# Graph layers on one core: moving the edge-feature loads of the second pass to another engine's DMA queue

## The edit

In the second pass ScalarE issues the edge-feature loads, from its own DMA queue: at every second step, behind the two copies `T_copy`, it loads the two groups that are used two and three steps later. SyncE issues the first two loads and then only fetches side tiles, a whole tile at a time, waiting only for the tile's numbers and for its buffer. In the first pass ScalarE's 32 packs of four rows, which it fetches over 28 steps, have their double packs at steps 4, 10, 16 and 22 instead of 7, 14, 21 and 28, so that the last step fetches one pack.

```diff
+LONG = (4, 10, 16, 22)
...
+        def load_pair(eng, i, r):
+            eng.dma_start(ea[:, r % R:r % R + 2, :, :].rearrange("p g j c -> p g (j c)"),
+                          ea_v[:, bass.ds(i * R + r, 2), :]).then_inc(s_ea[r % R // 2], 16)
...
@@ SyncE
-            def body(i, steps):
-                for k in steps:
-                    if k % 2 == 0 and not (isinstance(i, int) and i * R + k < R):
-                        sp.wait_ge(s_T, freed(i, k + 1, R))
-                        load_pair(i, k)
-                    which, part = k // (SPAN // 2), k % (SPAN // 2)
-                    if part == 0:
...
-                    fetch_rows(sp, SP, side_row2, which, part * 8, part * 8 + 8, kv_table, side2, s_fetched2)
+            def tile(n, which):
+                sp.wait_ge(s_number[which], n * 16 + (NUMBERED[which] + 16))
+                sp.sem_inc(s_tick, 1)
+                sp.wait_ge(s_spliced[which], n * BODY + SPLICED[which])
+                sp.sem_inc(s_tick, 1)
+                fetch_rows(sp, SP, side_row2, which, 0, P, kv_table, side2, s_fetched2)
...
+            with sp.Fori(0, BODIES - 1) as n:
+                tile(n, 0)
+                fetch_number(sp, side_row2, 0, n * SPAN + (SPAN + SPAN // 2 - 1), s_number)
+                tile(n, 1)
+                fetch_number(sp, side_row2, 1, n * SPAN + (2 * SPAN - 1), s_number)
+            tile(BODIES - 1, 0)
+            tile(BODIES - 1, 1)
+
+            for pair in range(3):
+                store_rows(pair * 8, pair * 8 + 8)
...
@@ ScalarE, first pass
-                        c0, c1 = ((at - 1) * 32) // 28, (at * 32) // 28
+                        c0, c1 = at - 1 + sum(at > n for n in LONG), at + sum(at >= n for n in LONG)
                         fetch_rows(act, ACTE, side_row, 2, c0 * 4, c1 * 4, x, side, s_fetched)
...
@@ ScalarE, second pass
+                def next_loads(r):
+                    g = i * R + r if isinstance(i, int) else R
+                    if r % 2 == 0 and 2 <= g <= FULL - 2:
+                        act.wait_ge(s_Te, ready(i, r - 1))
+                        if g < FULL - 2:
+                            load_pair(act, i, r + 2)
+                        else:
...
                     if live(r):
                         window(r)
                         T_copy(r)
+                        next_loads(r)
                     if live(r - 2):
                         copy_indices(act, i, r - 2, s_kvg, s_idx2)
                         exp(r - 2)
```

More of the change, by code:

```diff
@@ L283, in body_turn @@
             return (i + r // R) // BODY * BODY if isinstance(i, int) else i + r // SPAN * BODY
+        ea_v = edge_attr[0:FULL * GE, :].rearrange("(g p j) c -> p g (j c)", p=P, j=J)
+        def load_pair(eng, i, r):
+            eng.dma_start(ea[:, r % R:r % R + 2, :, :].rearrange("p g j c -> p g (j c)"),
+                          ea_v[:, bass.ds(i * R + r, 2), :]).then_inc(s_ea[r % R // 2], 16)
         def fetch_number(eng, row, which, group, done):
@@ L432, in _ @@
                     load_ends(c, s_ends)
[L434 to L438, removed]
             sp.wait_ge(s_bn, 1)
@@ L442, in _ @@
             fetch_number(sp, side_row2, 1, SPAN - 1, s_number)
-            load_pair(0, 0)
-            load_pair(0, 2)
+            load_pair(sp, 0, 0)
+            load_pair(sp, 0, 2)
             def store_table(i, k0, k1):
@@ L486, in _ @@
-            sp.wait_ge(s_kvtab, 16 * (NK + 1))
[L487 to L500, removed]
@@ L754, in T_copy @@
                     act.copy(stC[:, r % 2, :], bank[1][0:W, :]).then_inc(s_tc, 1)
+                def next_loads(r):
[5 more added lines that the diff above has]
+                        else:
+                            e0, whole = FULL * GE, TAIL // J
+                            act.dma_start(ea[0:whole, 2, :, :].rearrange("p j c -> p (j c)"),
+                                          edge_attr[e0:e0 + whole * J, :].rearrange("(p j) c -> p (j c)", j=J)
+                                          ).then_inc(s_single, 16)
+                            act.wait_ge(s_single, 32)
+                            act.dma_start(ea[whole:whole + 1, 2, 0:TAIL % J, :].rearrange("p j c -> p (j c)"),
+                                          edge_attr[e0 + whole * J:E, :].rearrange("(a j) c -> a (j c)", a=1)
+                                          ).then_inc(s_ea[1], 16)
                 def exp(r):
```

## What the kernel has to compute

```python
# layer 0: mean and max over the incoming edges, two linear branches, batch norm
agg_sum = segment_sum(x[src], dst);  h_mean = agg_sum / max(deg, 1)
out1 = batch_norm(x @ W_self1 + h_mean @ W_neigh1)
hp = relu(x @ W_pool + b_pool);      agg_max = segment_max(hp[src], dst)
out2 = batch_norm(x @ W_self2 + where(deg > 0, agg_max, 0) @ W_neigh2)
x = layernorm(x + leaky_relu(out1 + out2))
# layer 1: attention with edge features, 8 heads of 12
Q, K, V = x @ Wq + bq, x @ Wk + bk, x @ Wv + bv
Eh = edge_attr_96 @ We + be
score = exp(clip(sum_over_head(K[src] * Q[dst] / sqrt(12) * Eh), -5, 5))
x = layernorm(x + segment_sum(V[src] * score, dst) / (segment_sum(score, dst) + 1e-6))
```

## The kernel as it stood

| | |
|---|---|
| time, median of 3 runs | 4147.66 us (4146.75 to 4153.65) |
| the profiled execution | 4143.35 us, span 4141.6 us |
| PE (TensorE matmul) busy | 3824.6 us (92%) |
| POOL (GpSimd) busy | 3019.7 us (73%) |
| DVE (VectorE) busy | 2289.2 us (55%) |
| ACT (ScalarE) busy | 1495.4 us (36%) |
| chain of waits, by engine | SPq 30%, PE 29%, issue 21%, POOL 12%, DMA 4% |
| chain of waits, by line | SPq L296 19%, POOL L567 11%, SPq L292 9% |

### One profiled run, no edit

How to read it: one execution, slowest core, us unless ns; L and a number is a source line. 1 busy time by engine, 2 the same in 40 slices (tenths; PEclk the granted TensorE clock), 3 DMA queues, 4 the chain that set the end, 5 groups by cost and what they waited for, 6 DMA issues and landing times.

```text
span 4141.6 us, 125732 instructions
## 1 busy us (share of the span) xinstructions
PE 3824.6 (92%) x30300; PEld 3326.7 (80%) x30300; DVE 2289.2 (55%) x5932; ACT 1495.4 (36%) x4259; POOL 3019.7 (73%) x3185
## 2 busy tenths in 40 slices
PE   7989998999899899899799999999999999999998
PEld 6777787787787787787688888888888888888887
DVE  6555555555455455555645555555555555555676
ACT  3333333333333333333433333333333333333344
POOL 7777777777777777777367777677777777777776
PEclk9999999999999999999799999999999999999999
DMA  3222222222222212221144444444444444444444
GB/s 95 42 42 43 43 43 42 43 43 42 43 42 43 43 42 42 43 42 41 52 113 118 122 118 115 113 115 119 119 120 118 115 115 119 118 115 117 119 131 110
DMA packets 227529, 337.67 MB, mean 82 GB/s; under 512 B 89357, under 2 KB 175672, under 8 KB 226824
## 3 DMA queue, kind: packets, MB, share of 16 engines
q0 software_dynamic: 126688, 233.82, 23.1%
q1 hardware_dynamic: 95736, 96.07, 7.8%
q10 hardware_dynamic: 4400, 0.55, 0.1%
HBM read 322.97 MB, written 7.22 MB: 80 GB/s over the span
## 4 chain that ended last, share of the span: by engine, by line
SPq 30%; PE 29%; issue 21%; POOL 12%; DMA 4%; DVE 2%; ACTq 1%; ACT 1%; DVEq 0%; POOLq 0%
SPq L296 19%; POOL kvg L567 11%; SPq L292 9%; PE bank L1358 6%; PE bank L1369 5%; PE bank L1401 4%; PE bank L1418 4%; PE bank L1360 3%; DMA kvg<-in_x_dram,idx 2%; PE bank L1410 2%; SPq L437 2%; PE bank L1519 1%; PE bank L1538 1%; PE bank L1555 1%; PE bank L1528 1%
## 5 line engine op out<-in xcount | busy, mean ns | idle before, releaser
L567 POOL DMA_INDIRECT kvg<-kv_table,idx x1588 | 1503.6, 947 | 549.3 <-issue 418.1
L567 POOL DMA_INDIRECT kvg<-in_x_dram,idx x1577 | 1493.9, 947 | 497.4 <-issue 458.0
L898 DVE TENSOR_TENSOR_SCAN scan<-keepC,scan,bank 96x512 f32<-96x512 bf16 x403 | 514.1, 1276 | 457.0 <-PE bank L1369 425.0
L1358 PE MATMUL bank<-ident,kvg 128*96 128x128 f32 x3224 | 455.3, 287 | 147.7 <-DMA kvg<-in_x_dram,idx 67.3
L1188 DVE COPY qwin<-bank 64x96 f32<-64x96 f32 x403 | 100.6, 250 | 805.8 <-PE bank L1555 678.9
L1418 PEld LDWEIGHTS bank<-S,scanE 128*96 128x96 f32 x3224 | 339.0, 168 | 249.7 <-issue 239.2
L1358 PEld LDWEIGHTS bank<-ident,kvg 128*96 128x96 f32 x3224 | 393.9, 174 | 174.1 <-DMA kvg<-in_x_dram,idx 86.5
L654 ACT COPY scanE<-bank 128x384 f32<-128x384 f32 x403 | 192.7, 478 | 855.1 <-PE bank L1410 687.2
L1519 PE MATMUL bank<-ident,S 128*64 128x128 f32 x3224 | 469.7, 292 | 13.7 <-DVE S L881 13.5
L1538 PE MATMUL bank<-qwin,scan 64*128 64x96 f32 x3224 | 464.7, 285 | 0.0
L1369 PE MATMUL bank<-eaC,w_pool 97*96 97x512 f32 x806 | 447.8, 638 | 0.0
(11 more groups left out here) (172 smaller groups left out, 5193.6 us busy)
## 6 DMA issues: line engine op xcount, KB each, us to landing
ea<-in_edge_attr_dram SPq DMA_DIRECT2D x201, 384.0 KB
msg<-in_x_dram SPq DMA_DIRECT2D x3072, 0.4 KB
scanE<-kv_table SPq DMA_DIRECT2D x3072, 0.8 KB
kvg<-kv_table,idx POOLq DMA_INDIRECT x1588
kvg<-in_x_dram,idx POOLq DMA_INDIRECT x1577
msg<-in_x_dram ACTq DMA_DIRECT2D x1408, 0.4 KB
kv_table<-stage SPq DMA_DIRECT2D x6, 672.0 KB, 3.8
xN<-in_x_dram SPq DMA_DIRECT2D x6, 336.0 KB, 3.2
```

What stands on the lines that cost most here:

```text
L567: pool.indirect_dma_start(out=to[:, q, j, :], out_offset=None, in_=table, in_offset=bass.IndirectOffsetOnAxis(ap=idx[:, q, j:j + 1], axis= ...
L898: dve.tensor_tensor_scan(out=scan[:, r % 2, :], data0=keepC[:, r % 2, :], data1=bank[2 + r % 2][0:D, :], initial=scan[:, (r + 1) % 2, GE - ...
L1358: pe.matmul(bank[0][0:D, j:GE:J], xg[:, r % R, j, 0:D], ident[:, :], start=True, stop=True)
```

## Expected

The prediction took SyncE's queue to bound the second pass before the change and GpSimd's gathers after, as they already did the first: 4148 - 38 (second pass) - 4 (first pass) = 4106 us, range 4085 to 4135 us.

## Timing with the edit

The kernel needs nearly the same time, 0.39% less.

The changed kernel took 4127.26 us (median of 5 runs, 4122.82 to 4130.87) against 4147.66 us: ratio 0.9961, 95% interval 0.9948 to 0.9974, so 20 us or 0.4% less. Timed again, beside its two halves, it took 4137.05 us against 4142.61 us (0.9993, 0.9976 to 1.001). The second interval reaches past 1, so that timing alone shows no gain. The gain is small and it varies; the experiments go after both.

A forecast was written before the change was run, and what follows sets the result against it.

The forecast's parts named there:

- SyncE's queue holds the second pass, GpSimd's gathers come next, at 1.25 us each: Second pass: SyncE's queue sets the pace before the change; gathers lie just below, at 157.5 us for 126 a body.
- 155 us a body for SyncE before any wait: Second pass before the change: sixteen two-step pairs of four packs and one edge load, 9.67 us each, on SyncE's queue.
- A late edge load makes TensorE wait through a whole landing of about 4.1 us: Second pass before the change: when SyncE comes late, its load comes late and TensorE waits the whole landing, about 4.1 us.
- The edge loads fit on ScalarE: Second pass: a load starting after step r's copies is needed at r+2, some 6 us later; a 4.1 us landing fits.
- Of some 55 us in which GpSimd is held back in the second pass, 49 of them in the 1600 us, 38 come out: Second pass: at most 49 us in the profiled stretch, perhaps 55 in all, were recoverable; the forecast took 38.
- loop ends and the clock: Second pass: body ends and clock dips will still disturb GpSimd, the reason for taking 38 us of perhaps 55.
- 4 us from the first pass's short last step: First pass, already at GpSimd's pace: the shorter last step gives about 1 us a body at most, 4 us in all.
- The ScalarE issue is absorbed by idle time: Second pass: ScalarE, busy 36% of the span, gets a 0.40 us issue every second step, expected to fit its idle time.

## Review

### Why the prediction was right about the order of the engines and wrong about the size

The forecast was 4106 us: 38 us off the second pass and 4 us off the first. Measured were 20 us off, and 6 us when the same kernel was timed again, with an interval of the ratio (0.9976 to 1.001) that reaches past 1. The main cause: before the change SyncE's queue held the second pass at 162.4 us a body, and after it GpSimd's gathers hold it. At their own pitch of 1.25 us they would take 157.5 us a body, only a little less. They were kept from that pitch (1255 gathers in 1600 us make 160.6 us a body), as far as the traces show mostly by stretches in which TensorE ran at 1.2 instead of 2.4 GHz, called half clock here.

- *SyncE's queue holds the second pass, GpSimd's gathers come next, at 1.25 us each.* Right in the order. With 80 gathers left out the kernel before lost only 5 us (4139.2 against 4144.4 us), the changed kernel 70 us (4057.1 us). The sum behind it was short: it had 155 us a body for SyncE before any wait, less than the 157.5 us of the gathers. The body took 162.4 us, with no wait of SyncE's queue in the profile of 1600 us; what fills the other 7 us was not followed.
- *A late edge load makes TensorE wait through a whole landing of about 4.1 us.* Overstated: in 1600 us before the change TensorE waited 63 times, 68 us in all, 1.1 us on average and 3.3 us at most.
- *The edge loads fit on ScalarE.* Right for the steady part: those 68 us are gone, and no engine waited for an edge load in these 1600 us after. With SyncE's old waits for transposes put back and the loads left on ScalarE the time was 4123.9 us, so the move of the loads made the gain, not the freer row fetching.
- *Of some 55 us in which GpSimd is held back in the second pass, 49 of them in the 1600 us, 38 come out.* This is the term that was mis-sized. In the profiled run the pass became 20 us shorter, and 18 of the 49 us came out; in the profile of the second timing 10 us did (1249 gathers, 39 us still lost). The forecast had named loop ends and the clock, but kept only a remainder for them, as though they were fixed. But a TensorE that is no longer held by SyncE is held by the gathers instead: VectorE's waits for gathers rose from 12 to 101 us, and TensorE's waits for `S`, a tile that VectorE builds behind them, from 4 to 45 us. Each time the granted clock fell from 2.4 to 1.2 GHz in these 1600 us, TensorE had such a wait of 0.7 to 2.1 us; nine of the 14 stood behind a gather, five behind a pause of about 3 us that VectorE makes once a body. Behind seven of the 14, some 11 to 21 us later, GpSimd found no free buffer and stopped, mostly for 2.5 to 3.5 us, once for 6.8 us. The time at half clock in the pass was 207 us in this run and 237 to 266 us in four others of kernels with the same loads, against 183 and 202 us in two that load on SyncE. The gain varies along with it: twelve runs of the same kernel lay between 4125.8 us at a mean clock of 0.951 and 4160.4 us at 0.940, with a correlation of -0.83. That the half clock is what holds the rest back is read from these rows, and no run isolates it.
- *4 us from the first pass's short last step.* Nothing: alone it took 4143.0 against 4142.6 us. The first pass goes at the gathers' pitch with or without it.
- *The ScalarE issue is absorbed by idle time.* Missed at the end of the pass: the last group is loaded in two pieces, with a wait for the landing of the first between them. On SyncE the two issues stood 6.0 us apart, and no engine waited for an edge load there; on ScalarE they stand 6.4 us apart, with one wait of 6.1 us in which no copy or exponential runs. In the three profiles that load on SyncE 20.2 to 20.5 us lie behind the last gather, in the eight that load on ScalarE 24.3 to 27.7 us. That was read from the traces, and no run took the wait away.

The Trainium skill, "TensorE: Matmul & The Clock Gate", section "A second HAM failure mode: psum-queue depth-cycling", tells of a kernel that cycles through PSUM banks, in which short idle gaps between groups of matmuls make the engine swing between its two clock levels, at a cost in throughput. The trace agrees on the swing, with slices at 0.50 and 1.00 and a wait of 1.24 us ahead of a fall; the waits here are for VectorE.

What stays open: one added matmul a step cut half clock in the pass to 88 us and gave the shortest pass with all gathers in it (2003.6 us), at 4116.8 us, but its interval overlaps that of the first timing without it. With two a step half clock fell further and the time rose to 4172.5 us, TensorE being busy 1995 of 2010 us. That the clock costs these microseconds is argued from timeline and correlation, and not shown by a run that changes the clock alone. Nor did a run remove VectorE's pauses, or let VectorE build `S` ahead of the work that waits for a gather.

### What to carry to other kernels

When a change takes the pacing engine off the path, count the gain only up to the next engine's pitch, and then ask what that engine's waits do to TensorE: a TensorE that waits for a slower engine has gaps, and behind such gaps its clock fell here for 3 to 27 us at a time. Move a load to another queue only after reading every wait that moves with it, the last iteration's above all. Where one kernel's runs spread by as much as its gain, time its halves beside it on one chip before giving either of them a share.

### What the runs showed that was not expected

- Added work made the kernel faster, or at least no slower: one more matmul of 128 columns in each step, 4116.8 us against 4127.3 us, with half clock in the second pass down from 207 to 88 us.
- With 80 gathers left out, or with work added to TensorE, every fall of the clock that was left between 2300 and 3900 us came at VectorE's pause of about 3 us, once a body at most.
- The second pass's length varied by 23.5 us between profiled runs of kernels with the same second pass (2017.2 to 2040.7 us), while the gathers' pitch stayed at 1.25 us.
